# A token stage unrolled over its groups, with the first pair's score stacks built and loaded inside it

## The diff under test

- The eight groups are written out instead of looped. All waits on primed semaphores are replaced by waits that begin at the first group that needs them.
- The first pair's q and k rows go from each of the first four groups' output tiles straight into the builder's `qk` tile, beside the stores to DRAM. The decay tables are loaded after group 1.
- The builder's chunks are put at other places in VectorE's and ScalarE's programs, over groups 3 to 7.
- ScalarE applies the normalisation (scale and shift); VectorE only measures.
- The stacks of the first head of pair 0 belong to the builder, which both blocks share, and are filled within the token stage, level by level as chunks are done. The attention block no longer loads them.
- v's scratch is stored as `[P, BLOCKS, EMBED]` without the columns of ones; a pair's load takes 16 columns (64 bytes) at a time, and the ones are written once into `v_ones` by VectorE.
- Order of the first loads, and some small constants, change as shown.

```diff
 class PairBuilder:
...
+        self.q_stack = sb("q_stack0", [STACK + MAXROWS, 2, RAW + 1, HALF], F16)
+        self.k_stack = sb("k_stack0", [STACK + MAXROWS, RAW + 1, SEQ], F16)
...
+    def take_rows(self, sp, k, tile, at, done):
+        half = P // 2
+        sp.dma_start(self.qk[k * half:(k + 1) * half, at:at + GROUP],
+                     tile[0:ROWS].unsqueeze(1).broadcast_to([ROWS, DECAYS, GROUP])).then_inc(done, QUADS)
+
+    def load_part(self, sp, stack, h, k, done, level, count, first, columns):
+        row = (2 * k + h) * ROWS
+        hi, lo = self.hi, self.lo
+        for j, part in enumerate((hi, lo, hi) if k else (hi, hi, lo)):
+            rows = slice(j * ROWS, (j + 1) * ROWS)
...
+            sp.dma_start(dst, part[row:row + ROWS, level:level + count, first:first + columns]).then_inc(done, QUADS)
...
 # token_block, sync
+            def store_qk(g):
+                b, at, u = g // HALF_GROUPS, g % HALF_GROUPS * GROUP, g % 2
+                sp.wait_ge(k_taken, 2 * g + 2)
+                if g < HALF_GROUPS:
+                    builder.take_rows(sp, 1, k_out[:, u, 0], at, rows_in[g])
+                sp.wait_ge(q_taken, 2 * g + 2)
+                if g < HALF_GROUPS:
+                    builder.take_rows(sp, 0, q_out[:, u, 0], at, rows_in[g])
...
+            def load_raw():
+                sp.wait_ge(builder.lo_ready, 3)
+                builder.load_part(sp, builder.k_stack, 0, 1, stack_in, RAW, 1, 0, SEQ)
+                builder.load_part(sp, builder.q_stack, 0, 0, stack_in, RAW, 1, 0, SEQ)
+
+            def load_level(level):
+                sp.wait_ge(builder.lo_ready, 2 * level + 4)
+                builder.load_part(sp, builder.k_stack, 0, 1, stack_in, level, 1, 0, SEQ)
+                builder.load_part(sp, builder.q_stack, 0, 0, stack_in, level, 1, 0, HALF)
+
+            load_x(0)
+            load_w(2, "Wv")
+            load_x(1)
+            load_w(1, "Wk")
+            load_w(0, "Wq")
+            load_w(3, "Wo")
...
+            for g in range(GROUPS):
+                store_v(g)
+                if g + 3 < GROUPS:
+                    load_x(g + 3)
+                store_qk(g)
+                if g == 1:
+                    sp.wait_ge(tables_out, 2 * QUADS)
+                    builder.load_tables(sp, 0, tables_in)
+                    spread_hat(sp, scr, 0, 2).then_inc(hat_spread, QUADS)
+                if g == GROUPS - 3:
+                    load_raw()
+                    load_level(0)
+                if g == GROUPS - 2:
+                    load_level(1)
+            load_level(2)
+            load_level(3)
...
-            for u in range(2):
-                sp.wait_ge(stored[u], (HALF_GROUPS // 2 + 1) * STORES * QUADS)
-            builder.load(sp, 0)
...
+            sp.wait_ge(stack_in, 3 * (2 + 2 * RAW) * QUADS)
...
 # token_block, vector
-                    x_hat_of(g + 2, u)
...
+            take_v(3)
+            rest(0)
+            x_t_of(4)
+            measure(5)
+            invert(5)
             product(2)
+            take_v(4)
+            rest(2)
+            x_t_of(5)
+            measure(6)
+            invert(6)
             product(3)
...
             rest(1)
-            rest(2)
+            take_v(5)
             product(4)
+            x_t_of(6)
+            measure(7)
+            invert(7)
             rest(3)
-            body(HALF_GROUPS + 2, 0, 1)
             product(5)
+            take_v(6)
             rest(4)
+            x_t_of(7)
             product(6)
             rest(5)
             product(7)
-            body(HALF_GROUPS + 3, 1, 0)
             rest(6)
+            take_v(7)
             product(8)
             rest(7)
             product(9)
             rest(8)
             rest(9)
...
 # token_block, scalar
+            def normal(g):
+                u = g % 2
+                act.wait_ge(shift_ready, g + 1)
+                for t in range(TILES):
+                    ins = nc.scalar.activation(x[:, u, t], x[:, u, t], ACT.Identity, bias=shift[:, u, t:t + 1],
+                                               scale=rstd[:, u, t:t + 1])
+                ins.then_inc(hat_done, 1)
...
+            casts = ((), (), (0,), (2,), (1, 3), (4,), (5, 6, 7), (8, 9))
+            for g in range(GROUPS):
+                if g + 1 < GROUPS:
+                    x_t_of(g + 1)
+                if g + 2 < GROUPS:
+                    root(g + 2)
+                    normal(g + 2)
+                if g < GROUPS - 1:
+                    take_qk(g)
+                for c in casts[g]:
+                    cast(c)
+                if g == GROUPS - 1:
+                    take_qk(g)
...
 # attention_and_ffn_block
-                sp.dma_start(v_ones[h][:], scr["v"].rearrange("b (h s) p k c -> (b h) s p k c", s=2)[pair, h]
-                             ).then_inc(v_in[h], QUADS)
+                head = 2 * (pair % PAIRS) + h
+                sp.dma_start(v_ones[h][:, :, 0:HEAD_DIM],
+                             scr["v"][pair // PAIRS][:, :, head * HEAD_DIM:(head + 1) * HEAD_DIM]).then_inc(v_in[h], QUADS)
...
+            sp.sem_inc(raw_in[0], 2 * PART_DMAS * QUADS)
             for x in range(2):
-                load_k(0, x)
-                load_q(0, 0, x)
+                sp.sem_inc(k_in[0][x], PART_DMAS * QUADS)
+                sp.sem_inc(q_in[0][0][x], PART_DMAS * QUADS)
             load_mask(0, 0)
-            load_raw(0, 1)
             load_mask(1, 0)
...
+            for h in range(2):
+                nc.vector.memset(v_ones[h][:, :, HEAD_DIM:ROWS], W_SCALE).then_inc(ones_ready, 1)
```

More of the change, by code:

```diff
@@ L59, in lead @@
     return ap.unsqueeze(1).broadcast_to([p, n, x])
[L62 to L78, removed]
 def spread_hat(eng, scr, first, last):
@@ L125, in load, with load_tables @@
                          ).then_inc(self.qk_in, QUADS)
+        self.load_tables(sp, pair, self.qk_in)
+    def load_tables(self, sp, pair, done):
+        half = P // 2
+        tables = self.scr["table"].rearrange("(k h s) n x -> k h s n x", k=2, s=2)
         for k in range(2):
@@ L130, in load @@
                              tables[1 - k, pair % PAIRS, s].unsqueeze(0).broadcast_to([HEAD_DIM, DECAYS, 2 * HALF])
-                             ).then_inc(self.qk_in, QUADS)
+                             ).then_inc(done, QUADS)
+    def take_rows(self, sp, k, tile, at, done):
+        half = P // 2
+        sp.dma_start(self.qk[k * half:(k + 1) * half, at:at + GROUP],
[5 more added lines that the diff above has]
+            rows = slice(j * ROWS, (j + 1) * ROWS)
+            if k:
+                dst = stack[rows, level:level + count, first:first + columns]
+            elif columns == HALF:
+                dst = stack[rows, first // HALF, level:level + count, :]
+            else:
+                dst = stack[rows, :, level]
+            sp.dma_start(dst, part[row:row + ROWS, level:level + count, first:first + columns]).then_inc(done, QUADS)
     def loaded(self, builds):
-        return self.LOADS * QUADS * (builds + 1)
+        return self.LOADS * QUADS * builds
     def at(self, c):
@@ L240, in token_block @@
         k_out = sb("k_out", [P, 2, 2, GROUP])
[L241 to L245, removed]
+        v_out = sb("v_out", [P, 2, TILES, EMBED])
+        stats = sb("stats", [P, 2, TILES, 6])
+        mv = sb("mv", [P, 2, TILES, 2])
+        rstd = sb("rstd", [P, 2, TILES])
+        shift = sb("shift", [P, 2, TILES])
+        warm = sb("warm_root", [P, 1])
         turn = ctx.enter_context(nc.psum_tensor("turn", [P, EC, GROUP], F32))
@@ L255, in token_block @@
         mix_diff, mix_exp, mix_ready, decay_ready = sem("mix_diff"), sem("mix_exp"), sem("mix_ready"), sem("decay_ready")
-        pool_step, dve_first = sem("pool_step"), sem("dve_first")
+        pool_step, dve_first, dve_step = sem("pool_step"), sem("dve_first"), sem("dve_step")
         power_ready, hat_ready, tables_out = sem("power_ready"), sem("hat_ready"), sem("tables_out")
-        hat_spread = sem("hat_spread")
+        hat_spread, stack_in, tables_in = sem("hat_spread"), sem("stack_in"), sem("tables_in")
+        rows_in = [sem(f"first_rows{g}") for g in range(4)]
         x_loaded = [sem(f"x_loaded{u}") for u in range(2)]
         stored = [sem(f"stored{u}") for u in range(2)]
-        hat_done, sqrt_in, sqrt_out = sem("hat_done"), sem("sqrt_in"), sem("sqrt_out")
+        sqrt_in, sqrt_out, shift_ready, hat_done = sem("sqrt_in"), sem("sqrt_out"), sem("shift_ready"), sem("hat_done")
         turned, xt_dve, xt_act = sem("turned"), sem("xt_dve"), sem("xt_act")
@@ L273, in _, with load_x @@
         def _(sp):
[L274 to L288, removed]
+            def load_x(g):
+                if g >= 2:
+                    sp.wait_ge(turned, g - 1)
+                sp.dma_start(x[:, g % 2], x_groups[g]).then_inc(x_loaded[g % 2], QUADS)
@@ L289, in store @@
                 for m in range(2):
-                    sp.dma_start(scr["k"][b, m, :, bass.ds(at, GROUP)], k_out[:, u, m, :]).then_inc(stored[u], QUADS)
```

(199 more changed lines are left out.)

126 lines of the change are left out of this document (36 added, 90 removed).

## The program it belongs to

```python
x = L0_attn_x                                   # (2, 2048, 256) f32
x = x + attn(layernorm(x), Wq, bq, ..., decay_params, mix_weights)
x = x + ffn(layernorm(x), ...)                  # weights rounded to -1, 0, 1
# attn, 16 heads of 16:
q, k, v = (proj(W, b) for W, b in ...)
scores = einsum('bhqd,bhkd->bhqk', q, k) / sqrt(16)
masks = clip(decay_params, 0.01, 0.9999)[:, :, None, None] ** abs(t[:, None] - t[None, :])
scores = scores * einsum('hnqk,hn->hqk', masks, softmax(mix_weights))
out = einsum('bhqk,bhkd->bhqd', softmax(scores), v)
```

## The kernel as it stood

| | |
|---|---|
| median of 3 runs | 1832.07 us (1829.93 to 1840.29) |
| profiled execution, its own time | 1830.4 us |
| its span in the trace | 1828.6 us |
| PE busy | 1758.2 us, 96% |
| DVE busy | 1564.7 us, 86% |
| ACT busy | 1325.0 us, 72% |
| POOL busy | 772.9 us, 42% |
| mean granted TensorE clock | 0.975 |

### One profiled run, no edit

How to read it: one execution, slowest core, us unless ns; L and a number is a source line. 1 busy time by engine, 2 the same in 40 slices (tenths; PEclk the granted TensorE clock), 3 DMA queues, 4 the chain that set the end, 5 groups by cost and what they waited for, 6 DMA issues and landing times.

```text
span 1828.6 us, 31975 instructions
## 1 busy us (share of the span) xinstructions
PE 1758.2 (96%) x11794; PEld 783.8 (43%) x11794; DVE 1564.7 (86%) x3687; ACT 1325.0 (72%) x1519; POOL 772.9 (42%) x403
## 2 busy tenths in 40 slices
PE   7849999999999999999999999999999999898998
PEld 4513444444444444444444444444444444334666
DVE  6669999999999999999999999999999999775785
ACT  3455777777778787878787878686868787565555
POOL 4005455454636372727281819090918182130110
PEclk9867999999999999999999999999999999999999
DMA  6885655646464646464637373736363744623541
GB/s 207 258 224 140 147 131 118 141 106 145 105 145 105 153 106 153 103 156 91 158 89 160 91 161 86 161 91 158 92 156 95 161 98 115 167 74 85 137 117 35
DMA packets 131528, 238.68 MB, mean 131 GB/s; under 512 B 27264, under 2 KB 64528, under 8 KB 121104
## 3 DMA queue, kind: packets, MB, share of 16 engines
q1 hardware_dynamic: 129152, 235.74, 53.6%
q10 hardware_dynamic: 2144, 0.40, 0.1%
q0 software_dynamic: 80, 0.54, 0.1%
HBM read 71.18 MB, written 40.65 MB: 61 GB/s over the span
## 4 chain that ended last, share of the span: by engine, by line
PE 86%; DVE 4%; ACT 1%; DMA 1%; SPq 1%; issue 1%; ACTq 0%; DVEq 0%
PE ring L1460 28%; PE ring L1413 27%; PE tile L1444 23%; PE tile L1441 3%; PE tile L1500 2%; PE ring L1519 2%; DVE part_max L1205 1%; PE ring L1427 1%; SPq L837 1%; DVE qk L1287 1%; PE ring L1478 1%; DVE z_lo L1283 1%; DMA inv_scratch<-inv 1%; PE ring L1486 0%; ACT z_hi L1127 0%
## 5 line engine op out<-in xcount | busy, mean ns | idle before, releaser
L1167 ACT ACTIVATE probs<-tile 128x1024 f32<-128x1024 f32 x1024 | 1000.4, 1023 | 342.1 <-PE tile L1441 191.4
L1205 DVE TENSOR_REDUCE part_max<-ring 128x1 f32<-128x512 f32 x1536 | 965.8, 684 | 131.0 <-PE ring L1413 129.0
L1413 PE MATMUL ring<-k_stack,q_stack 96*128 96x512 f16 (+2 forms) x3072 | 715.3, 314 | 31.7 <-DMA q_stack<-lo 15.3
L1444 PE MATMUL tile<-q_stack,k_stack 98*128 98x512 f16 (+2 forms) x2560 | 585.8, 326 | 2.9 <-ACT probs L1167 2.7
L1460 PE MATMUL ring<-probs,v_ones 128*32 128x512 f32 x4096 | 547.8, 606 | 0.0
L1413 PEld LDWEIGHTS ring<-k_stack,q_stack 96*128 96x128 f16 x3072 | 263.9, 99 | 533.0 <-DVE part_max L1205 397.4
L1046 POOL TENSOR_TENSOR diag<-diag,row_max 128x1024 f32<-128x1024 f32 x64 | 121.3, 1895 | 662.8 <-DVE row_max L1218 662.8
L1444 PEld LDWEIGHTS tile<-q_stack,k_stack 98*128 98x128 f16 x2560 | 249.9, 98 | 278.8 <-ACT probs L1167 9.1
L1207 DVE TENSOR_REDUCE part_max<-ring 128x1 f32<-128x384 f32 x512 | 280.6, 548 | 8.2 <-PE ring L1413 8.2
L190 POOL TENSOR_TENSOR decayed<-qk,table_in 128x1024 f32<-128x1024 f32 x120 | 282.6, 2360 | 8.1
L204 POOL TENSOR_TENSOR lo<-decayed,hi 128x1024 f16<-128x1024 f32 x120 | 256.1, 2134 | 10.1 <-ACT hi L198 10.1
(11 more groups left out here) (146 smaller groups left out, 947.3 us busy)
## 6 DMA issues: line engine op xcount, KB each, us to landing
q_stack<-hi SPq DMA_DIRECT2D x320, 128.0 KB, 3.8
k_stack<-hi SPq DMA_DIRECT2D x128, 256.0 KB, 4.3
q_stack<-lo SPq DMA_DIRECT2D x160, 128.0 KB, 3.0
table_in<-table_scratch SPq DMA_DIRECT2D x64, 256.0 KB, 8.2
k_stack<-lo SPq DMA_DIRECT2D x64, 256.0 KB, 3.7
out_scratch<-heads_out SPq DMA_DIRECT2D x64, 256.0 KB, 3.2
v_scratch<-v_out SPq DMA_DIRECT2D x8, 1024.0 KB, 6.3
qk<-q_scratch SPq DMA_DIRECT2D x16, 512.0 KB, 5.0
```

The costliest lines, as they stand in the source:

```text
L1167: nc.scalar.activation(probs[:, t % 4], tile[t % 2][:].rearrange("p a b -> p (a b)"), ACT.Exp, scale=1.0 / (SCALE * SCALE * HEAD_DIM ** 0. ...
L1205: nc.vector.tensor_reduce(out[:, k:k + 1], ring_bank(n), AX.X, ALU.max).then_inc(ring_free, 1)
L1413: last = nc.tensor.matmul(ring[:, n % RING, col:col + width], q_stack[h][0:STACK, q // UNIT_SLOTS, level, q0:q0 + P], k_stack[h][0:STACK, ...
L1444: last = nc.tensor.matmul(out, k_stack[h][:, level, kb * P:(kb + 1) * P], q_stack[h][:, half, level, col:col + width], start=bank not in s ...
```

## On the chip

The edit hardly moved the run time (-0.38%).

| | before | after |
|---|---|---|
| median of 20 runs | 1837.62 us (1828.71 to 1840.29) | 1827.85 us (1825.41 to 1830.56) |
| ratio, 95% interval | | 0.9962 (0.9951 to 0.9973) |
| profiled execution, its own time | 1830.4 us | 1825.84 us |
| its span | 1828.6 us | 1824.0 us |
| last remainder of the first pair's chunks ends | 105.40 us | 104.16 us |

The forecast was 1814 us, 18 us less. The ratio says 7 us less (0.0038 of 1832), the two traces 4.6 us. The 20 runs of before lie in two clusters, nine from 1828.7 to 1832.2 and eleven from 1837.5 to 1840.3, of which the trace is in the lower, and those after in one, so the times give more than the traces; what parts the clusters is not known here. In the trace nearly all of it is there when the loop over pairs begins (153.01 - 148.93 = 4.1 us), so the first 150 us are what has to be explained.

A forecast was written before the change was run, and what follows sets the result against it. Hand-overs, not work, were taken to bound the first 125 us; with the last remainder at about 95 and most stack loads moved earlier, maxima start at about 104 instead of 122: 18 us saved, 1832 to 1814 us, range 1806 to 1824.

The forecast's parts named there:

- The rest of the kernel keeps its length: Behind the first 125 us: the remaining 1700 us are TensorE's and keep their length.
- TensorE's lost 10 us in the middle of the token stage come back: Token stage, 70 to 90 us: 64 lost matmuls, about 10 us, all regained; last remainder at about 95 instead of 105.40.
- ScalarE's normalising fits: Token stage: ScalarE has room for the added normalising, as it was busy 3.9 of 10 us.
- Behind the last remainder 7 us of loads and 1.4 us of barrier: End of token stage: six issues of 0.57 us, landing 3.7; barrier near 102.5, maxima at about 104, before counted as 122.
- The way to end slower, 64-byte loads of v that hold the stack loads behind them: Loop over pairs: v loads last 8.2 us, 4.5 us in each of 16 pairs, 1886 us; slower in all 0.05.

## Looking back

### Why the prediction was wrong

The main cause: the normalising that the change gives to ScalarE lies in a chain through ScalarE and VectorE that each group of tokens has to go through, and that chain, above all with the chunks' casts in it, is longer than TensorE's work on a group. With VectorE normalising as before the change, and all else as changed, the last remainder of the first pair's chunks ends at 94.05 us instead of 104.16, the loop over pairs begins at 137.98 instead of 148.93, and the kernel takes 0.9906 (0.9881 to 0.9932) of the time before instead of 0.9962.

The forecast was 1814 of 1832 us, which is 0.990. That this run's ratio meets it is partly luck: its loop begins 15.0 us earlier than before the change and its trace is 13.7 us shorter, not 18, and the ratio gives more than the traces.

- **The rest of the kernel keeps its length: right.** From the first tile to the last product the loop over pairs took 1512.4 us before, 1512.6 after.
- **TensorE's lost 10 us in the middle of the token stage come back and the last remainder is done at about 95 us: wrong, and this is the step that failed.** Against 64 matmuls in a full window of 10 us, 64 in all were missing before the change and 68 after. The last remainder ended at 104.16, where with VectorE normalising it ended at 94.05. The reason given, that ScalarE's normalising fits because ScalarE was busy 3.9 of 10 us, took a busy share for a place in the order. ScalarE did have the time: 6.3 of 10 us busy after (30 to 50 us). But its four instructions (2.08 us) start when VectorE has measured a group, TensorE's transposes wait for them, and behind them in ScalarE's order stand the taking of k and q (2.4 us) and the cast of the next x, on which VectorE's next measuring waits. That round took 9.14 us where TensorE needs 8.67. Of the 10.1 us by which the last remainder came later, 2.2 were lost before the third group's x was done, 0.5 in the round without chunks, 7.0 in the four with chunks and the rest behind them. With casts and remainders of chunks in it, rounds took 10.3 to 13.4 us; with VectorE normalising the same rounds took 8.7 to 11.2. Moving five of these casts, and their remainders, to where ScalarE waits anyway, with no work taken away, brought the last remainder from 104.16 to 101.12.
- **A second wait that the forecast did not count:** a group of x, issued behind the table loads and 8.4 us on its way, held VectorE for 2.95 us in the changed kernel and still for 2.65 with VectorE normalising. It is no part of the 10.1 us between the two, but of what is left; no run removes it.
- The Trainium skill's page "Perfetto Trace Analysis" says under "Identifying the Most-Contended Engine" to find the bottleneck engine by occupancy, its busy share, for ScalarE and VectorE among others. Here the busy shares alone do not show it: the chain that set the pace of the round without chunks ran through ScalarE at 63% busy and VectorE at 35 to 59% (30 to 50 us). The advice of the same page of the Trainium skill under "Optimization Strategy", to look for the gaps on the engine in question and for what ends them, does lead to the line: from 20 to 100 us TensorE waited 8.5 us for ScalarE's normalising.
- **Behind the last remainder 7 us of loads and 1.4 us of barrier, so the row maxima start 9 us behind it: right in kind, too small.** Only six issues were counted, those of the last level of stacks. The last token group's five stores and the loads of two levels, seventeen issues, were still to come at 104.16, and the start came 13.8 us behind the last remainder instead of 9. With VectorE normalising, and so the last remainder at 94.05, it was 13.0, so this term alone would have moved the forecast by some 4 us. Loading two levels at a time cut it to 11.8 us, and issuing the stack loads from GpSimd instead of the sync engine to 11.2; neither kernel was faster than the changed one beyond the noise (0.9963 both, against 0.9962).
- The Trainium skill's page "Trainium Kernel Development and Optimization" says under "Key Constraints" that DMAs issued from several engines run on the same 16 DMA engines, and that issuing from several saves only the issue time. The run that issued the stack loads from GpSimd is in keeping with this: everything was issued 4.1 us behind the last remainder instead of 11.4, but the maxima started only 2.6 us nearer to it, and the last stores of q took 5.0 us to land instead of 3.1 to 3.4.
- **The way to end slower, 64-byte loads of v that hold the stack loads behind them: it did not happen.** Packets under 512 bytes rose from 27264 to 93088 but a load of v took 3.6 us to land, not 8.2 (3.3 before the change), and the loop over pairs kept its length to 0.3 us, so these loads lie off its path.
- **Moving the stack loads under the token stage: the part that gained.** With them put back behind the barrier and the rest as changed, the loop began at 158.23 us, 9.3 us later than in the changed kernel and 5.2 later than before. So the gain of about 4 us in the trace is that part's 9.3 less the 5.2 that the rest cost (7.1 less 3.0, if the 2.2 us by which that run's last remainder came later are put down to the spread of single traces). Where the rest cost it: in that run the attention block's first VectorE instruction started at 112.18 against 106.88 before, behind the last token group's stores, which the change puts behind the last casts.

### What to carry to other kernels

Before work is moved to an engine because it is idle, write down the round that it joins: each step from one group's hand-over to the next, in each engine's program order, with its length. In this kernel the sum was longer than the bottleneck's own work on a group, and the move slowed the bottleneck although the engine's busy share was low. And when a stage is shortened, count everything that its last queue still has to issue behind the last result, stores too.

### What the runs showed of the hardware that was not expected

- A load of one stack part cost the sync queue 0.6 us to issue; the two q loads from the high halves took 1.23 us together with one level each and 2.58 us with two. The same one-level loads took GpSimd 0.5 us each.
- In the window from 60 to 70 us of the changed kernel, behind TensorE's longest wait for ScalarE (4.2 us, which began with the late x), its granted clock was 0.66 of full speed as the window's mean, so part of it at the lower of its two levels (1.2 of 2.4 GHz), and only 29 of 64 matmuls were done, though TensorE counts as busy for 7.65 us: part of the price of a hole is paid behind it. With VectorE normalising TensorE's longest wait of this kind was 1.7 us, and the clock was 1.00 in all windows from 20 to 90 us.
